# Two routers' logits joined from an old part and an update part, and final rows made by the last experts

## The diff under test

In layer 0, the router's logits are made of two products: the old normalised h (already turned for the recurrence) by the router weights, and the gated recurrence by the output weights times the router weights freed of their mean, which the kernel multiplies together once at its start. VectorE joins them with the old deviation, the new inverse deviation and the bias. In layer 1, the router weights stand as eight more columns beside the value weights and, multiplied by the centred output weights, as eight more columns beside `wo`; the block of the second router is gone, and the block of attention's output also takes the statistics, normalises, and stores the normalised rows and h to a DRAM table of rows of 513 numbers, whose last one is the gate. The last experts gather these rows, and scatter gate times result plus h into the output; the block with the weighted sum is gone. The output tensor has padded rows behind the tokens, which the host cuts off. Both slot tables have one tile less. The expert weights of layer 1 are issued in the block of the choice under capacity. `WD` is D + E.

```diff
-            def route(b):
-                for q in range(Q):
-                    turn("R", b, q, xr, xr_ready)
-                t = AT["L", b, 0]
+            def small_logits(kind, b, left, right):
+                t = AT[kind, b, 0]
                 take_bank(t)
-                pe.wait_ge(t_read, t)
                 for n in range(TB):
                     for c in range(C):
-                        last = pe.matmul(bank(t)[:, n * E:(n + 1) * E], xrt[:, c * S + n * P:c * S + (n + 1) * P],
-                                         router[:, c * E:(c + 1) * E], start=(c == 0), stop=(c == C - 1))
+                        last = pe.matmul(bank(t)[:, n * E:(n + 1) * E], left(c, n), right(c), start=(c == 0), stop=(c == C - 1))
                 last.then_inc(t_made, 1)
+            def old_logits(b):
+                small_logits("L", b, lambda c, n: xt_of(b, c, 1, n * P, P), lambda c: router[:, c * E:(c + 1) * E])
+            def gated_part(b):
+                pe.wait_ge(gated_ready, (b + 1) * C)
+                small_logits("M", b, lambda c, n: gated[:, c * S + n * P:c * S + (n + 1) * P], lambda c: out_router[:, c * E:(c + 1) * E])
+            def turn_output_weights():
+                pe.wait_ge(later_in, 16 * (len(constants) + 2))
+                for c in range(C):
+                    last = pe.matmul(ps_o[:, CHUNK:CHUNK + E], st["ones"][:, :], router[:, c * E:(c + 1) * E], start=(c == 0), stop=(c == C - 1))
+                last.then_inc(mean_made, 1)
+                for c in range(C):
+                    for d in range(C):
+                        last = pe.transpose(ps_o[:, (c * C + d) * P:(c * C + d + 1) * P], weight(3, c, d * P, P), ident[:, :])
+                last.then_inc(wo_turning, 1)
+            def route_output_weights():
+                pe.wait_ge(even_ready, 1)
+                pe.wait_ge(wo_turned_ready, 1)
+                for c in range(C):
+                    for d in range(C):
+                        last = pe.matmul(ps_o[:, 2 * CHUNK + c * E:2 * CHUNK + (c + 1) * E], wo_turned[:, (c * C + d) * P:(c * C + d + 1) * P],
+                                         even_router[:, d * E:(d + 1) * E], start=(d == 0), stop=(d == C - 1))
+                last.then_inc(routing, 1)
...
+            turn_output_weights()
             for b in range(B):
                 if b > 0:
+                    gated_part(b - 1)
                     output(b - 1)
                 project(b, 1)
+                if b == 0:
+                    route_output_weights()
+                    pe.wait_ge(routing_ready, 1)
                 if b < B - 1:
                     for q in range(Q):
                         turn("X", b + 1, q, xn, xn_ready)
-                if b > 0:
-                    if b == 1:
-                        pe.wait_ge(later_in, 16 * (len(constants) + 2))
-                    route(b - 1)
+                old_logits(b)
                 if b < B - 1:
                     project(b + 1, 0)
+            gated_part(B - 1)
             output(B - 1)
-            route(B - 1)
...
-            def take_routed(b):
-                for q in range(Q):
-                    half, c = q // C, q % C
-                    t = AT["R", b, q]
-                    act.wait_ge(t_made, t + 1)
-                    act.activation(xrt[:, c * S + half * CHUNK:c * S + (half + 1) * CHUNK], bank(t), ACT.Copy).then_inc(t_read, 1)
-                t = AT["L", b, 0]
+            def take_logits(kind, b, to):
+                t = AT[kind, b, 0]
                 act.wait_ge(t_made, t + 1)
-                act.activation(logits[:, b * TB * E:(b + 1) * TB * E], bank(t)[:, 0:TB * E], ACT.Copy).then_inc(t_read, 1)
+                act.activation(to[:, b * TB * E:(b + 1) * TB * E], bank(t)[:, 0:TB * E], ACT.Copy).then_inc(t_read, 1)
...
+            act.wait_ge(mean_made, 1)
+            act.activation(neg_mean[:, :], ps_o[:, CHUNK:CHUNK + E], ACT.Copy, scale=-1.0 / D).then_inc(mean_ready, 1)
+            act.wait_ge(wo_turning, 1)
+            act.activation(wo_turned[:, :], ps_o[:, 0:C * D], ACT.Copy).then_inc(wo_turned_ready, 1)
...
-                    take_routed(b - 1)
+                take_logits("L", b, logits)
...
+                s.mark(dve.scalar_tensor_tensor(out=few(h_dev, q), in0=h_mv[:, 2 * q * HT + 1:2 * (q + 1) * HT:2], scalar=LN_EPS,
+                                                in1=few(h_rstd, q), op0=ALU.add, op1=ALU.mult))
...
+            def join_logits(b):
+                dve.wait_ge(t_read, max(AT["L", b, 0], AT["M", b, 0]) + 1)
+                of = lambda a: a[:, b * TB * E:(b + 1) * TB * E].rearrange("p (n e) -> p n e", e=E)
+                per_token = lambda a: a[:, b * TB:(b + 1) * TB].unsqueeze(2).to_broadcast([P, TB, E])
+                s.step(dve.tensor_tensor(of(logits), of(logits), per_token(h_dev), ALU.mult))
+                s.step(dve.tensor_tensor(of(logits), of(logits), of(gated_logits), ALU.add))
+                s.step(dve.tensor_tensor(of(logits), of(logits), per_token(r_rstd), ALU.mult))
+                s.mark(dve.tensor_tensor(of(logits), of(logits), b_sb[:, :].unsqueeze(1).to_broadcast([P, TB, E]), ALU.add))
...
-def route(nc, st, tag, w_router, bias, xn_dram, w1, w2, experts_in):
...
+    XR, ROW = (4, D) if not last else (8, 2 * D + 1)
...
-            for c in range(5):
+            for c in range(8):
                 step(0, c)
             with eng.Fori(0, LOOPS) as i:
-                for c in range(5, 13):
+                for c in range(8, 16):
                     step(i, c)
-            for c in range(5, 8):
+            for c in range(8, LEFT):
...
-                tile_need(pool, x_turned, i, c + 1 - X4)
+                if not last:
+                    tile_need(pool, x_turned, i, c + 1 - XR)
                 pool.sem_inc(passed, 1)
-                pool.indirect_dma_start(out=slot(xin, c, X4, D), out_offset=None, in_=xn_dram,
+                pool.indirect_dma_start(out=slot(xin, c, XR, ROW), out_offset=None, in_=xn_dram,
                                         in_offset=bass.IndirectOffsetOnAxis(ap=rows_now[:, 2 * (c % X8):2 * (c % X8) + 1], axis=0),
-                                        ).then_inc(x_in[c % X4], 16)
+                                        ).then_inc(x_in[c % XR], 16)
...
+            for stored, count in rows_stored:
+                pool.wait_ge(stored, count)
...
+                if last:
+                    x = slot(xin, c, XR, ROW)
+                    dve.scalar_tensor_tensor(out=slot(yout, c, X4, D), in0=y, scalar=x[:, 2 * D:2 * D + 1], in1=x[:, D:2 * D],
+                                             op0=ALU.mult, op1=ALU.add).then_inc(y_ready, 1)
...
-def combine_top1(nc, st, y_dram, out):
...
+            sp.dma_start(wo_sb[:, :].rearrange("p (c n) -> p c n", c=C)[:, :, 0:D], wo.rearrange("(c p) n -> p c n", p=P)).then_inc(wo_in, 16)
...
+            def route_contexts():
+                pe.wait_ge(even_ready, 1)
+                for c in range(C):
+                    for d in range(C):
+                        last = pe.transpose(ps_s[:, (c * C + d) * P:(c * C + d + 1) * P], wo_even[:, c * D + d * P:c * D + (d + 1) * P], ident[:, :])
+                last.then_inc(wo_turning, 1)
+                pe.wait_ge(w_in, 4 * 16)
+                pe.wait_ge(wo_turned_ready, 1)
+                for c in range(C):
+                    for d in range(C):
+                        last = pe.matmul(ps_s[:, CHUNK + c * E:CHUNK + (c + 1) * E], wo_turned[:, (c * C + d) * P:(c * C + d + 1) * P],
+                                         wv_sb[:, d * WD + D:(d + 1) * WD], start=(d == 0), stop=(d == C - 1))
+                last.then_inc(routed, 1)
...
-                        last = pe.matmul(ps_v[:, (n % 2) * CHUNK:(n % 2) * CHUNK + D], xt[:, c * S + n * P:c * S + (n + 1) * P],
-                                         wv_sb[:, c * D:(c + 1) * D], start=(c == 0), stop=(c == C - 1))
+                        last = pe.matmul(ps_v[:, (n % 2) * CHUNK:(n % 2) * CHUNK + WD], xt[:, c * S + n * P:c * S + (n + 1) * P],
+                                         wv_sb[:, c * WD:(c + 1) * WD], start=(c == 0), stop=(c == C - 1))
...
+                    t = b * TB + n
+                    act.activation(logits[:, t * E:(t + 1) * E], ps_v[:, (n % 2) * CHUNK + D:(n % 2) * CHUNK + WD], ACT.Copy,
+                                   scale=dev[:, t:t + 1])
...
+            dve.wait_ge(wo_in, 16)
+            by_row = lambda v: v[:, :].rearrange("p (c n) -> p c n", c=C)
+            s.step(dve.tensor_reduce(wo_mean[:, :], by_row(wo_sb)[:, :, 0:D], AX_X, ALU.add))
+            s.step(dve.tensor_scalar_mul(wo_mean[:, :], wo_mean[:, :], 1.0 / D))
+            dve.tensor_tensor(by_row(wo_even), by_row(wo_sb)[:, :, 0:D], wo_mean[:, :].unsqueeze(2).to_broadcast([P, C, D]),
+                              ALU.subtract).then_inc(even_ready, 1)
...
+            for q in range(HQ):
+                sp.wait_ge(xn_ready, q + 1)
+                at = (q % 4) * HT * D
```

(160 more changed lines are left out.)

272 lines of the change are left out of this document (88 added, 184 removed).

## The computation

```python
h = tok(x, emb, alpha, beta)
h = h + rwkv(layernorm(h))                       # output = rwkv @ Wo.T
# layer 0 experts: top 2 of 8
xn = layernorm(h); logits = xn @ Wr + br
topv, topi = top_k(logits, 2); gates = softmax(logits where selected)
h = h + sum_e gates[:, e] * (relu(xn @ W1[e] + b1[e]) @ W2[e] + b2[e])
xn = layernorm(h)
q, k, v = xn @ w_q, xn @ w_k, xn @ w_v           # 16 heads of 16, 4 sequences of 1024
h = h + (num / den) @ w_o                        # block maxima, as in ring attention
# layer 1 experts: every expert takes its 512 most probable tokens, each token has one expert
xt = layernorm(h); probs = softmax(xt @ Wg)
_, top_idx = top_k(probs.T, T // E)
tok2exp = argmax over the experts that took the token (over all, if none did)
out = h + probs[tok2exp] * (gelu(xt @ W1[tok2exp]) @ W2[tok2exp])
```

## The kernel as it stood

| what | value |
|---|---|
| time, median of 3 runs | 1984.88 us (1983.89 to 1989.13) |
| the profiled execution's own time | 1982.6 us |
| its span in the profile | 1981.0 us |
| TensorE busy (matmul) | 1646.2 us, 83% |
| VectorE busy | 1292.0 us, 65% |
| ScalarE busy | 996.4 us, 50% |
| GpSimd busy | 381.5 us, 19% |
| mean granted TensorE clock | 0.893 |

### Profiler output for the unedited kernel

One profiled execution on the slowest core, in us unless ns is written; L12 is line 12 of the kernel. 1 busy time (PEld: TensorE's weight loads), 2 busy tenths in 40 slices (PEclk: granted clock), 3 DMA queues, 4 the chain that ended last, 5 costly groups with the idle time before them and its releaser, 6 DMA issues. The chain is left out here.

```text
span 1981.0 us, 30608 instructions
## 1 busy us (share of the span) xinstructions
PE 1646.2 (83%) x8710; PEld 932.4 (47%) x8720; DVE 1292.0 (65%) x2550; ACT 996.4 (50%) x1348; POOL 381.5 (19%) x645
## 2 busy tenths in 40 slices
PE   2767894479999957989999999999999996348992
PEld 1334553479999934533332332332333236338992
DVE  6799986544444443658888888887888726472222
ACT  4455543114444435637776777776777762004440
POOL 7000000015554520001111111111111100004550
PEclk9977895569999979989999999999999998558996
DMA  4000000512222247540333222222222233501225
GB/s 142 0 0 22 22 0 22 191 62 70 71 70 66 70 132 189 120 117 21 68 62 56 52 51 52 56 51 52 51 51 52 81 119 99 171 0 58 70 71 184
DMA packets 88411, 143.46 MB, mean 72 GB/s; under 512 B 19700, under 2 KB 49140, under 8 KB 88116
## 3 DMA queue, kind: packets, MB, share of 16 engines
q1 hardware_dynamic: 71208, 91.79, 18.7%
q0 software_dynamic: 17072, 50.09, 8.2%
HBM read 87.30 MB, written 48.50 MB: 69 GB/s over the span
## 5 line engine op out<-in xcount | busy, mean ns | idle before, releaser
L1985 DVE TENSOR_REDUCE mx<-at_pr 128x2 f32<-128x512 f32 x960 | 608.1, 686 | 90.6 <-PE at_pr L1873 90.6
L1952 ACT ACTIVATE at_ex<-at_pk 128x1024 f32<-128x1024 f32 x512 | 496.4, 1021 | 185.9 <-PE at_pk L1887 182.1
L1873 PE MATMUL at_pr<-at_k,at_q 96*128 96x512 bf16 x960 | 333.9, 388 | 11.3 <-issue 6.9
L1887 PE MATMUL at_pk<-at_q,at_k 108*128 108x512 bf16 x1024 | 306.0, 381 | 0.9 <-ACT at_ex L1952 0.2
L1897 PE MATMUL at_pv<-at_ex,at_v 128*32 128x512 f32 x2048 | 273.6, 606 | 0.6 <-ACT at_ex L1952 0.6
L1055 POOL DMA_INDIRECT x_xin<-xn,x_rows_now x112 | 108.3, 967 | 600.1 <-DVE x_rows_now L1133 567.4
L1098 PE MATMUL x_ph<-x_xt,x_w_now 128*128 128x128 f32 x1792 | 222.6, 278 | 0.0
L1873 PEld LDWEIGHTS at_pr<-at_k,at_q 96*128 96x128 bf16 x960 | 95.2, 99 | 254.5 <-DVE mx L1985 151.5
L1098 PEld LDWEIGHTS x_ph<-x_xt,x_w_now 128*128 128x128 f32 x1792 | 213.4, 195 | 0.1
L1107 PE MATMUL x_py<-l_w_sb,x_hidt 128*128 x896 | 211.8, 379 | 0.0
L1186 ACT ACTIVATE x_w_now<-l_w_sb 128x1024 f32 x112 | 118.2, 1057 | 150.0 <-PEq L47 132.4
(11 more groups left out here) (282 smaller groups left out, 1894.9 us busy)
## 6 DMA issues: line engine op xcount, KB each, us to landing
l_w_sb<-in_L_ffn_W SPq DMA_DIRECT2D x32, 512.0 KB, 9.1
qk_groups<-qk_parts SPq DMA_DIRECT2D x32, 384.0 KB, 4.6
at_q<-qk_groups SPq DMA_DIRECT2D x96, 128.0 KB, 4.0
at_k<-qk_groups SPq DMA_DIRECT2D x96, 128.0 KB, 5.9
c_y<-y POOLq DMA_DIRECT2D x16, 512.0 KB, 5.5
contexts<-at_raw POOLq DMA_DIRECT2D x31, 256.0 KB, 4.2
at_v<-v_all SPq DMA_DIRECT2D x16, 272.0 KB, 7.2
xn<-fr_xr SPq DMA_DIRECT2D x8, 512.0 KB, 2.8
```

The lines of the kernel that those rows point to most:

```text
L1873: pe.matmul(ps_r[:, r * CHUNK:(r + 1) * CHUNK], qs[u][0:QROWS, j * S + t * P:j * S + (t + 1) * P], ks[u][0:QROWS, j * S + half * CHUNK:j * ...
L1887: last = pe.matmul(ps_k[:, j * CHUNK:(j + 1) * CHUNK], ks[u][:, j * S + kt * P:j * S + (kt + 1) * P], qs[u][:, j * S + half * CHUNK:j * S ...
L1952: act.activation(ex[:, at:at + 2 * CHUNK], ps_k[:, pair * 2 * CHUNK:(pair + 1) * 2 * CHUNK], ACT.Exp).then_inc(exp_done, 1)
L1985: dve.tensor_reduce(mx[:, to:to + 2], ps_r[:, r * CHUNK:(r + 1) * CHUNK] .rearrange("p (k c) -> p k c", c=KEYS), AX_X, ALU.max).then_inc(m ...
```

## On the chip

Faster: a run takes 3.1% less time than it did.

The changed kernel took 1920.73 us (median of 4 runs, 1917.98 to 1923.61) where the kernel before took 1984.39 beside it (1976.65 to 1989.13): a ratio of 0.9688 [0.9664, 0.9711], 63.7 us less. It was forecast at 1909, in a range from 1890 to 1932, so the time lies inside the range and 11.7 us above the forecast. The profiled execution took 1917.98 us, its span is 1916.3, and the mean granted clock of TensorE is 0.904 (before 0.893).

What follows compares the result with a forecast made beforehand. Four serial stretches between whole-program barriers were taken to bound the run, so shortening one shortens it. Savings 27 + 7.5 + 35 + 11, less 5 given back, make 75.5 us: 1909 us, range 1890 to 1932.

Steps and rivals of the forecast that it cites:

- The end: After the last expert scatter: loading results, gated adds and output stores disappear, saving about 27 us.
- The slot tiles: Both expert passes lose one slot tile, 3.74 us each, saving 7.5 us.
- Division to search: From attention's last context division to the capacity search: 58.3 us shrinks to 22 to 23, saving 35 us.
- the last three quarters of the tiles: After the last division (2.3 us), three remaining four-tile quarters of statistics, adds and logit operations, 4 us each, take 12 us.
- about 8: Before the capacity search: last square root, normalisation, store issue, barrier and late start together take about 8 us.
- The first stage: Layer 0's router: VectorE's waits shrink, less the second small matmuls and four joins; net saving 11 us.
- the wait of 9.77 us before the last numerator: First stage: VectorE's 9.77 us wait for ScalarE's exponentials should fall away, with shorter waits in earlier sequences.
- the second small product: First stage: a second set of small matmuls ahead of the last output costs up to 6.97 us.
- Given back: Logit columns, weight folding, 32 extra small ScalarE copies in the projection stage and longer gathered rows cost 5 us.
- The other side: Gate store holds the first gather, longer rows stall 39 tiles 2 us each: about 1995 us; slower was given 0.02.

## Review

### Why the prediction was right, and where it was wrong

**The main cause.** The changed kernel is 63.7 us faster (1920.73 against 1984.39) mainly because two serial stretches went: the second router's chain, 29.8 us between the last division of attention and the capacity search (58.31 to 28.51), and the weighted sum at the end, 26.3 us between the last scatter and the end (36.87 to 10.58). TensorE was busy in 38.7 of the 58.31 us, and in none of the 36.87. Another 8.2 us are the experts' two passes, with one slot tile less in each. These three make 64.3 of the 64.7 us of span. With the weighted sum put back alone the kernel took 1944.84 us and its end 37.45 again; with the second router's block put back alone, 1955.0 and 65.0 from division to search. The projections and attention, half of the span, took 926.7 us in both, so the gain is not a matter of the clock there.

**The end: 27 us forecast, 26.3 measured.** The reading held. What starts behind a barrier and behind the last piece of work is on the path with its full length, and it could be read as the distance from the load of the results to the end. The gate's multiplication and the addition of h cost nothing in their new place: the scatter's period stayed 3.73 us.

**The slot tiles: 7.5 forecast, 8.2 measured** (5.4 in layer 0, 2.8 in layer 1). In layer 1 the tile's 3.74 us lost 0.95 to the longer way of the first tile, from its gather to its scatter (13.36 to 14.31 us), with rows of twice the length. In layer 0, 1.6 us more than a tile went. Two other kernels with the old number of tiles took 332.8 and 333.2 us there, against 334.8 in the kernel before, so this much is within what that stretch varies by.

**Division to search: 35 us forecast, 29.8 measured; a step failed here.** The forecast gave 14.3 us to the division and the last three quarters of the tiles, and "about 8" to the last square root, the normalisation, the issue of the stores, the barrier and a late start. The division and the quarters up to the last statistics took 12.9 us (1635.73 to 1648.66), so that part held. The term of 8 was mis-sized: from there to the search 15.6 us passed. It counted the stores' issue as a small item. But h itself, 4 MB, is now stored there as well, and SyncE's queue issued the stores one behind the other: 2.5 us for each store of h, 7.79 for the last two of the normalised rows (5.37 and 2.39). The rows were normalised 8 us before the search; VectorE waited 10.52 us at the barrier for that queue. With h's stores moved into the next block, behind the weights' issue, the stretch took 18.49 us, less than the 22 to 23 that were forecast, and the whole 1910.14 (the kernel before beside it 1977.62). There only 6.4 us passed from the last statistics to the search (1650.67 to 1657.06). So h's stores took 10.0 us of the possible gain: 7.2 in the wait at the barrier (10.52 to 3.31), and 2.8 ahead of it, where ScalarE also waited 3.09 and 0.41 us for stores of normalised rows to land.

The weights' issue, which the change took out of this stretch, was worth 4.0 us: the kernel before with that move alone needed 54.31 us. From there to the 18.49 us lie 35.8, which is what the router's own chain is worth without the two queues of issues. 35.8 and 4.0, less 10.0, are the 29.8 that came: the two savings together were larger than the 35 forecast for them, and h's stores were the cost that it missed. These are single profiles: the changed stretch measured 27.0 to 29.0 us in four other kernels that leave it as it is, so a microsecond or two of each term is open.

The Trainium skill ("DMA: Bandwidth & Descriptors", section "Issuing engines are not separate DMA queues") calls the time on the sequencer for initiating a DMA usually small beside the DMA itself. Here it was 2.5 us of a store that took 20.4 us from issue to landing, so small in that sense; but the block's end waited for the issue and not for the landing: the last store of h was issued by 1663.34 and the search began at 1664.24.

**The first stage: 11 us forecast, 1.0 measured; the term was mis-sized.** The forecast set the wait of 9.77 us before the last numerator, and shorter waits in earlier sequences, against the second small product (32 matmuls of the gated recurrence by the folded router weights, up to 6.97 us) and four joins on VectorE. The wait did go. The step that failed is that the product was counted once, ahead of the last output. It stands on TensorE in every sequence, ahead of the output product and of the next sequence's projection; ScalarE copies that projection out, and VectorE then waits for ScalarE. The rows after of the second sequence's end:

```profile
214.90 7.00 PE L297 MATMUL fr_pt<-fr_out_router,fr_gated 128*128 128x8 f32 x32 [2.19 <-DVE fr_gated L608]
221.75 8.77 PE L286 MATMUL fr_po<-fr_w,fr_gated 128*128 128x256 f32 x32
230.37 3.60 PE L275 MATMUL fr_pp<-fr_mix,fr_w 128*128 128x512 f32 x8
```

and before, where nothing stood ahead:

```profile
207.91 8.86 PE L277 MATMUL fr_po<-fr_w,fr_gated 128*128 128x256 f32 x32 [1.88 <-DVE fr_gated L571]
216.61 3.60 PE L266 MATMUL fr_pp<-fr_mix,fr_w 128*128 128x512 f32 x8
```

The output product begins 6.85 us after the small one and 13.84 later than before; the 6.99 that are left had built up by then, most of it in the same way one sequence ahead. There ScalarE's copy of the projection and VectorE behind it waited so after the change:

```profile
149.74 0.60 ACT L414 ACTIVATE fr_kvr<-fr_pp 128x512 f32<-128x512 f32 x1 [5.48 <-PE fr_pp L275]
...
168.60 0.16 DVE L542 SCALAR_TENSOR_TENSOR fr_r_off<-fr_r_mv,fr_r_rstd 128x4 f32<-128x4 f32 x1 [3.74 <-ACT fr_r_rstd L366]
```

and the same copy before:

```profile
143.61 0.60 ACT L386 ACTIVATE fr_kvr<-fr_pp 128x512 f32<-128x512 f32 x1 [0.51 <-PE fr_pp L266]
```

From the running-maximum scan of the first half to that of the second half, the second sequence grew by 5.9 us (41.78 to 47.72) and the third by 7.5 (35.55 to 43.04). At the last sequence's second scan the changed kernel was 12.8 us behind (302.38 to 315.18). From there to the last output's first addition it won 9.9 with the wait that went and lost 6.8 to the product (that addition's wait grew from 3.87 to 10.70), and from the addition to the search, where the old router's transposes and products had stood, it won 10.7 (26.29 to 15.55), a gain that the forecast did not name. 12.8 + 6.8 - 9.9 - 10.7 is -1.0, a draw. Two runs show what the product costs. With it moved behind the output product the stage ended 6.1 us sooner (358.74), most of it at the last output, and the whole took 1909.63 us. With the product, its copy and its addition left out the stage ended 18.7 us sooner (346.13), and the whole took 1899.42: 10.7 of them had come by the last sequence's second scan (304.46 instead of 315.18), so the larger part of its cost lay in the earlier sequences. With the old first stage put back the stage ended at 363.87, so next to nothing of the measured gain came from there.

**Given back: 5 us forecast, about 0.7 measured.** The projections took 161.4 us instead of 160.7 and attention 765.3 instead of 766.0, the start of the first weighted sum 0.7 more. The eight columns beside the weights and the small copies thus cost no more than that; the longer rows are in the 2.8 above.

**The other side did not happen.** The forecast's strongest doubt was that the store of the gates would hold the first gather and that longer rows would cost each of 39 tiles 2 us, about 1995 us in all; the tiles make 78 of the 86 us between that and 1909, and no row was given for the other 8. The store of the gates, 4096 pieces of four bytes, took 20.9 us to land, but landed at about 1745, and the first gather at 1751.79 waited for its slot table. The gathers of longer rows landed later, 3.4 us after their issue instead of 2.8 (medians), but GpSimd still issues one in 1.0 us and a tile still takes 3.73 us.

**The sum.** It was 75.5 us, and 64.7 of span came. The difference of 10.8 is 10.0 too much for the first stage and 5.2 for the middle, less 4.3 too much for what is given back, and less 0.1 of the rest (the end 0.7 too high, the tiles 0.7 too low, 0.2 between search and gather). The errors partly cancelled, 15.2 us of saving that did not come against 4.3 of cost that did not come either; that much of the total's closeness is luck.

### What to carry to other kernels

Work that is moved ahead onto an idle engine is free only where nothing that others wait for stands behind it in that engine's order: look up what the engine does next, and put the new work behind that; here the swap of two calls was worth 6 us of its stage. Where a block ends in a barrier, look at how long the issue of its stores takes: here it held the barrier, and stores that the next block doesn't need were better issued in the next block. And edits of a few microseconds are to be judged by the length of their own stage, since the whole time here moved by some 12 us for reasons elsewhere.

### What the hardware showed beyond that

**The same short gap of TensorE is sometimes followed by half the clock.** Attention is a loop, and at its turn TensorE stands still for some 2 us. In the changed kernel with the old first stage put back, one such gap in TensorE's timeline, and the windows around it (window, us, busy us of PE, PEld, DVE, ACT and POOL with counts, granted clock, DMA share, GB/s):

```profile
1218.78 0.60 PE L1775 MATMUL at_pr<-at_k,at_q 96*128 96x512 bf16 x1 [2.07 <-issue]
```

```profile
1212.00:1216.00 4.00, 4.00 (x25) 1.20 (x26) 3.70 (x7) 3.10 (x4) 1.51 (x5) 1.00 0.03 6
1216.00:1220.00 4.00, 1.93 (x11) 0.49 (x4) 1.34 (x3) 0.68 (x1) 0.03 (x1) 0.85 0.06 12
1220.00:1224.00 4.00, 2.50 (x8) 0.53 (x6) 1.50 (x3) 1.35 (x2) 0.00 (x0) 0.50 0.00 0
1224.00:1228.00 4.00, 4.00 (x21) 1.04 (x24) 2.49 (x4) 2.65 (x4) 0.55 (x1) 0.80 0.23 58
1228.00:1232.00 4.00, 4.00 (x28) 1.17 (x21) 3.32 (x7) 2.79 (x4) 0.09 (x1) 1.00 1.06 200
```

and the same turn in the changed kernel:

```profile
1207.79 0.39 PE L1827 MATMUL at_pr<-at_k,at_q 96*128 96x512 bf16 x1 [1.95 <-issue]
```

```profile
1200.00:1204.00 4.00, 4.00 (x26) 1.44 (x23) 3.32 (x6) 2.40 (x5) 0.59 (x2) 1.00 0.03 6
1204.00:1208.00 4.00, 2.06 (x13) 0.45 (x11) 1.91 (x4) 1.82 (x2) 0.95 (x3) 1.00 0.02 6
1208.00:1212.00 4.00, 4.00 (x16) 1.09 (x15) 2.67 (x4) 2.05 (x2) 0.00 (x0) 0.57 0.02 6
1212.00:1216.00 4.00, 4.00 (x25) 1.34 (x22) 2.88 (x6) 2.81 (x4) 0.55 (x1) 1.00 0.63 101
```

In the one the clock is at its lower level, 1.2 GHz, in a whole stretch of 4 us and parts of its neighbours, and TensorE stands still once more in it, 1.50 us before 1222.17; in the other it is so in most of one stretch and TensorE is busy again at once. In the kernel before, the gap at the same turn is the longest of the three, 2.19 us before 1212.76, and the granted clock stays at 1.00 from 1204 to 1228 us. So the gap's length alone does not decide it. Summed over attention from 920 to 1640 us, the clock withheld (one less the granted clock, times the time) is 10.8 us with the old first stage put back and about 2.4 in the changed kernel, where attention takes 775.7 and 765.3 us; in the kernel before it is 3.6 us with 766.0, and with the new first stage put into the kernel before 8.8 us with 773.2. So neither first stage goes with it: attention's instructions are the same, and in these four profiles its length goes with the lost clock. The Trainium skill ("TensorE: Matmul & The Clock Gate", section "Part 1: The HAM clock gate") says that the clock has two levels, and that the number of matmuls at the lower one differs between runs of one kernel, by the gate's phase when the kernel starts. These rows agree with the two levels, 1.00 and 0.50; that the phase also decides falls in the middle of a kernel, no run here shows. What sets which gap is followed by a fall was not tried, and stays open.

**A store's issue can take long.** In the changed kernel the 512 KB stores of normalised rows took up to 5.37 us to issue while h's stores were under way, and landed 12.8 to 21.0 us after; with h's stores moved into the next block the same eight stores took 0.36 to 0.38 us each and landed in 4.1 to 9.7. So h's stores cost the middle stretch more than their own issue, 10.0 us in all where three of them took 2.5 each in it.
